# First feed-forward layer by groups of four tiles, projections written in the order of the products, the second norm's factor on gate logits and weights, experts by half units

### What is the reference?

```python
def _L0_ffn_ref(x, gamma1, Wq, bq, Wdown, bdown, Wup, bup, Wo, bo, gamma2, Wg, bg, We):
    h = _rmsnorm(x, gamma1)                                   # D 128, H 16, HD 8, L 64, E 8
    q = (h @ Wq + bq).reshape(b, t, H, HD)
    kv = ((h @ Wdown + bdown) @ Wup + bup).reshape(b, t, H, 2 * HD)
    k, v = jnp.split(kv, 2, axis=-1)
    att = jax.nn.softmax(jnp.einsum('bthd,btgd->bthg', q, k) / np.sqrt(HD), axis=-1)
    out = jnp.einsum('bthg,btgd->bthd', att, v).reshape(b, t, D)
    x = x + (out @ Wo + bo)
    h2 = _rmsnorm(x, gamma2)
    gate = jax.nn.softmax(h2 @ Wg + bg, axis=-1)
    return x + jnp.einsum('btd,edf,bte->btf', h2, We, gate)

# in the whole
h = _layernorm(x, axis=-1) * (1 + ca) + sa
x = x + ga * _L0_attn_ref(h, ...)
h = _layernorm(x, axis=-1) * (1 + cb) + sb
x = x + gb * _L0_ffn_ref(h, ...)
...                                                           # layer 1: attention, then four rounds of a mixture of experts
```

### What was edited?

- LayerNorm statistics, roots and scales go by groups of four tiles, not eight. In `heads()` VectorE standardises and modulates every group itself (`modulated`), where ScalarE standardised and GpSimd modulated the second batch.
- The weights of q, k, v are laid out anew on GpSimd in two copies (`WUX`, `WQX`): for the first tile of a pair q and k come out with the head innermost, for the second with the dimension innermost, v apart. The q bias is a row of the same matmul.
- The order of work on every engine is a new list, in which projections stand between the pairs and each group's output, norm and gate follow it.
- The second norm's factor is no longer applied to the tokens: the raw sum is transposed, and `RRM` multiplies gate logits and gate weights.
- Expert units are four experts of two tiles; each unit's banks come free when its eight additions are done. ScalarE loads its function tables by small activations ahead of need (`tables`).

```diff
                 def qkv(t):
+                    pe.wait_ge(s["f_lat_copied"], t // GT + 1)
+                    if t >= 2:
+                        pe.wait_ge(s["f_qkv_copied"], t - 1)
                     bank = 6 + t % 2
-                        mm(PS[:, bank, 0:P], hT[:, P * t:P * t + P], FW[:, 0, :], start=True, stop=False)
-                        mm(PS[:, bank, 0:P], ONES[0:1, :], FB[0:1, 0, :], start=False, stop=True)
-                        mm(PS[:, bank, P:3 * P], LT[:, P * t:P * t + P], WUP[:, :], start=True, stop=True).then_inc(s["f_qkv"], 1)
+                    mm(PS[:, bank, 0:3 * P], LT[:, P * t:P * t + P], WUX[:, t % 2, :], start=True, stop=False)
+                    mm(PS[:, bank, 0:P], hT[:, P * t:P * t + P], WQX[:, t % 2, :], start=False, stop=True).then_inc(s["f_qkv"], 1)
...
+                def out_product(g):
+                    pe.wait_ge(s["f_turned"], turn_at["o", g] + 1)
+                    bank_one("o", g)
+                    mm(PS[:, 1, :], ONES[0:1, :], FB[0:1, :].unsqueeze(1).broadcast_to([1, GT, P]), start=True, stop=False)
+                    for t in range(GT):
+                        at = 512 * g + P * t
+                        last = mm(PS[:, 1, P * t:P * t + P], hT[:, at:at + P], FW[:, 2, :], start=False, stop=t == GT - 1)
+                    last.then_inc(s["f_o"], 1)
...
+                def experts(n):
+                    k, hf = n // 2, n % 2
...
+                    if before is not None:
+                        pe.wait_ge(s["f_mix"], E0 * (before + 1))
...
+                    for i in range(2):
+                        t = 2 * k + i
+                        last = mm(PS[:, bank + i, :], hT[:, P * t:P * t + P],
                                   WEG[:, t // TB, 4 * hf:4 * hf + 4, :].rearrange("p e f -> p (e f)"), start=True, stop=True)
                     last.then_inc(s["f_y"], 1)
...
                 pe.wait_ge(s["later_loaded"], NLATER)
-                turn_h(0)
+                pe.wait_ge(s["wux_ready"], 1)
+                turn("h", 0)
                 latents(0)
-                qkv(0)
+                for t in range(4):
+                    qkv(t)
                 add_scores(0)
-                turn_h(1)
+                turn("h", 1)
                 latents(1)
-                qkv(1)
+                qkv(4)
+                qkv(5)
                 add_scores(1)
-                for p in range(4):
-                    add_scores(p + 2)
-                    add_values(p)
+                qkv(6)
+                qkv(7)
+                add_values(0)
+                add_scores(2)
+                turn("h", 2)
+                latents(2)
+                add_scores(3)
+                qkv(8)
+                qkv(9)
+                add_values(1)
...
# ScalarE
+                def root_squares(n):
+                    g = n % G
+                    act.wait_ge(*(s["f_mod"], n + 1) if n < G else (s["f_x2"], g + 1))
+                    for t in range(GT * g, GT * g + GT):
+                        last = A(XH[:, t, :], HX[:, t, :], ACT.Square, scale=D ** -0.5, accum_out=SSQ[:, t:t + 1])
+                    alink(last)
+                    A(RMS[:, GT * g:GT * g + GT], SSQ[:, GT * g:GT * g + GT], ACT.Sqrt, bias=EPS6).then_inc(s["f_rms"], 1)
...
# VectorE
+                def modulated(g):
+                    four, b = slice(GT * g, GT * g + GT), GT * g // TB
+                    dve.wait_ge(s["ln_std"], G * LNF + g + 1)
+                    link(V.reciprocal(ST1[:, four], ST3[:, four]))
+                    for t in range(GT * g, GT * g + GT):
+                        last = V.tensor_scalar(XH[:, t, :], X[:, t, :], ST4[:, t:t + 1], ST1[:, t:t + 1], ALU.subtract, ALU.mult)
+                    link(last)
+                    link(V.tensor_tensor(HX[:, four, :], XH[:, four, :], group_row(b, 2), ALU.mult))
+                    V.tensor_tensor(HX[:, four, :], HX[:, four, :], group_row(b, 1), ALU.add).then_inc(s["f_mod"], 1)
...
-                            a = q.rearrange("p (h d) -> p d h", h=H).unsqueeze(3).broadcast_to([P, HD, H, H])
-                            c = kv.rearrange("p (g e) -> p e g", g=H)[:, 0:HD, :].unsqueeze(2).broadcast_to([P, HD, H, H])
-                            V.tensor_tensor(PROD[:, 0, :].rearrange("p (d h g) -> p d h g", d=HD, h=H), a, c, ALU.mult).then_inc(s["f_a"], 1)
+                            V.tensor_tensor(PROD[:, 0, :].rearrange("p (d h g) -> p d h g", d=HD, h=H),
+                                            q.rearrange("p (d h) -> p d h", d=HD).unsqueeze(3).broadcast_to([P, HD, H, H]),
+                                            k.rearrange("p (d g) -> p d g", d=HD).unsqueeze(2).broadcast_to([P, HD, H, H]),
+                                            ALU.mult).then_inc(s["f_a"], 1)
...
+                    link(V.tensor_tensor(GW[:, t, :], lg, to3(RRM[:, t], E0), ALU.mult))
...
+                    link(V.tensor_tensor(GW3[:, t], GW3[:, t], RRM[:, t], ALU.mult))
...
+                def mixed(n):
+                    k, hf = n // 2, n % 2
+                    dve.wait_ge(s["f_y"], n + 1)
+                    for e in range(4):
+                        for i in range(2):
+                            t, m = 2 * k + i, E0 * n + 2 * e + i
+                            if m >= 2:
+                                dve.wait_ge(s["f_mix"], m - 1)
+                            V.scalar_tensor_tensor(X[:, t, :], PS[:, slots[n][0] + i, P * e:P * e + P], GW[:, t, 4 * hf + e:4 * hf + e + 1],
+                                                   X[:, t, :], ALU.mult, ALU.add).then_inc(s["f_mix"], 1)
...
                 scores(0)
+                root_inverse(2)
                 scores(1)
+                root_inverse(3)
                 shifted(0)
+                values(0)
                 scores(2)
-                values(0)
                 shifted(1)
-                for p in range(3, 7):
-                    scores(p)
-                    normalised(p - 3)
-                    values(p - 2)
-                    shifted(p - 1)
+                for p in range(1, 4):
+                    scores(p + 2)
+                    values(p)
+                    shifted(p + 1)
+                    normalised(p - 1)
...
# GpSimd, before the first maxima of attention 0
+                pool.wait_ge(s["later_loaded"], NLATER)
+                for v in range(2):
+                    def laid(ap):
+                        return ap.rearrange("p (d h) -> p h d", h=H) if v == 0 else ap.rearrange("p (h d) -> p h d", h=H)
+                    up = WUB[:, P:3 * P].rearrange("p (h e) -> p h e", h=H)
+                    Q.tensor_copy(laid(WUX[:, v, 0:P]), WUB[:, 0:P].rearrange("p (h d) -> p h d", h=H))
+                    Q.tensor_copy(laid(WUX[:, v, P:2 * P]), up[:, :, 0:HD])
+                    Q.tensor_copy(WUX[:, v, 2 * P:3 * P].rearrange("p (h d) -> p h d", h=H), up[:, :, HD:2 * HD])
+                    last = Q.tensor_copy(laid(WQX[:, v, :]), FW[:, 0, :].rearrange("p (h d) -> p h d", h=H))
+                last.then_inc(s["wux_ready"], 1)
```

More of the change, by code:

```diff
@@ L585, in heads @@
             def heads():
-                def turn(g, full):
-                    for t in range(GT * g, GT * g + GT):
[L589 to L602, removed]
@@ L628, in add_values @@
                     last.then_inc(s["f_acc_c"], 1)
[L630 to L645, removed]
@@ L657, in gates @@
+                def gates(g):
+                    pe.wait_ge(s["f_turned"], turn_at["n", g] + 1)
+                    bank_one("g", g)
+                    for t in range(GT):
+                        at = 512 * g + P * t
                         last = mm(PS[:, 1, E0 * t:E0 * t + E0], hT[:, at:at + P], WG0[:, :], start=True, stop=True)
                     last.then_inc(s["f_gate"], 1)
-                def experts(t):
-                    bank, before = slots[t]
-                    if t == 0:
+                def experts(n):
+                    k, hf = n // 2, n % 2
+                    if n == 0:
@@ L663, in experts @@
                         pe.wait_ge(s["weg_ready"], 1)
-                    if before is None:
-                        pe.wait_ge(s["f_sub"] if bank == 2 else s["f_out"] if bank == 4 else s["f_qkv_copied"], (T if bank == 6 else TB))
-                    else:
-                        pe.wait_ge(s["f_y_used"], before + 2 - before % 2)
-                    for hf in range(2):
-                        last = mm(PS[:, bank + hf, :], hT[:, P * t:P * t + P],
+                        pe.wait_ge(s["f_turned"], turn_at["n", 0] + 1)
@@ L685, in heads @@
+                qkv(14)
+                qkv(15)
+                turn("o", 0)
+                add_values(3)
+                out_product(0)
                 add_scores(6)
-                turn_out(0)
-                out_product(0)
                 add_values(4)
                 add_scores(7)
+                turn("o", 1)
+                turn("n", 0)
+                out_product(1)
                 add_values(5)
-                turn_h2(0)
```

(220 more changed lines are left out.)

280 lines of the change are left out of this document (152 added, 128 removed).

### Where does the old version spend its time?

How to read it: one execution, slowest core, us unless ns; L and a number is a source line. 1 busy time by engine, 2 the same in 40 slices (tenths; PEclk the granted TensorE clock), 3 DMA queues, 4 the chain that set the end, 5 groups by cost and what they waited for, 6 DMA issues and landing times.

```text
span 1537.1 us, 20417 instructions
## 1 busy us (share of the span) xinstructions
PE 1207.6 (79%) x6858; PEld 645.4 (42%) x6858; DVE 1116.7 (73%) x2225; ACT 871.2 (57%) x1336; POOL 246.7 (16%) x305
## 2 busy tenths in 40 slices
PE   2658888884977796573777777777859999999998
PEld 2312222222656563230111111111348777787786
DVE  5777878743479654568888888887247777877786
ACT  2426666674310112250677777777447878778786
POOL 7220000001000101020000000000022233233322
PEclk9859999996679796885899999999859999999999
DMA  6011111100000000001000100100003111221111
GB/s 182 12 34 32 37 32 38 28 8 2 1 0 0 0 1 0 0 9 29 23 21 22 28 20 23 28 15 6 5 0 81 31 56 30 55 55 29 56 34 49
DMA packets 69410, 42.86 MB, mean 28 GB/s; under 512 B 49432, under 2 KB 58460, under 8 KB 67132
## 3 DMA queue, kind: packets, MB, share of 16 engines
q1 hardware_dynamic: 69308, 41.56, 11.1%
HBM read 23.76 MB, written 1.18 MB: 16 GB/s over the span
## 4 chain that ended last, share of the span: by engine, by line
PE 54%; DVE 26%; issue 10%; ACT 7%; SPq 1%; DMA 1%; POOL 1%; DVEq 0%; ACTq 0%; POOLq 0%
PE PS L550 13%; PE PS L516 10%; DVE NMA L1148 8%; PE PS L744 5%; PE PS L746 4%; PE PS L745 4%; PE PS L531 3%; ACT HMH L1018 2%; PE PS L627 2%; ACT XH L1015 2%; DVE PROD L1206 2%; DVE X L1249 2%; PE PS L669 2%; DVE HML L1438 2%; DVE PROD L1181 1%
## 5 line engine op out<-in xcount | busy, mean ns | idle before, releaser
L871 ACT ACTIVATE PB<-PS 128x1024 f32<-128x1024 f32 (+1 forms) x448 | 415.2, 932 | 179.9 <-PE PS L531 111.8
L516 PE MATMUL PS<-KT,QT 64*128 64x512 bf16 (+3 forms) x896 | 175.4, 382 | 171.9 <-DVE NMA L1148 115.0
L1148 DVE TENSOR_REDUCE NMA<-PS 128x1 f32<-128x512 f32 x384 | 247.4, 686 | 60.8 <-PE PS L516 58.2
L1438 DVE TENSOR_TENSOR HML<-XH,HMH 128x512 fp32r<-128x512 f32 x256 | 196.2, 780 | 79.4 <-ACT HMH L1018 72.0
L550 PE MATMUL PS<-PB,VA 128*32 128x512 f32 (+3 forms) x1792 | 253.1, 563 | 0.9 <-ACT PB L871 0.5
L516 PEld LDWEIGHTS PS<-KT,QT 64*128 64x128 bf16 x896 | 50.6, 93 | 425.5 <-DVE NMA L1148 198.6
L1015 ACT ACTIVATE XH<-PS,B 128x512 f32<-128x512 f32 x256 | 184.4, 720 | 27.4 <-PE PS L746 27.4
L1018 ACT ACTIVATE HMH<-PS,B 128x512 fp32r<-128x512 f32 x256 | 185.9, 726 | 0.0
L1148 DVE TENSOR_REDUCE NMB<-PS 128x1 f32<-128x512 f32 x256 | 164.9, 686 | 10.8 <-PE PS L516 10.6
L531 PE MATMUL PS<-QT,KT 64*128 64x512 bf16 (+3 forms) x896 | 164.8, 358 | 4.2 <-ACT PB L871 3.5
L1597 POOL TENSOR_TENSOR hT<-hT,HX 128x512 f32<-128x512 f32 x64 | 95.0, 1485 | 262.8 <-DVE HX L1447 262.7
(11 more groups left out here) (233 smaller groups left out, 1644.6 us busy)
## 6 DMA issues: line engine op xcount, KB each, us to landing
CWB<-chosen SPq DMA_DIRECT2D x16, 1024.0 KB, 5.0
KT<-KP SPq DMA_DIRECT2D x192, 32.0 KB, 2.0
QT<-QP SPq DMA_DIRECT2D x192, 32.0 KB, 2.0
hT<-OT SPq DMA_DIRECT2D x64, 32.0 KB
X<-in_L_attn_x SPq DMA_DIRECT2D x2, 512.0 KB, 5.2
CSV<-in_rope SPq DMA_DIRECT2D x1, 1024.0 KB, 4.8
W<-in_L_ffn_W SPq DMA_DIRECT2D x1, 1024.0 KB, 6.6
W<-in_L_ffn_W SPq DMA_DIRECT2D x4, 256.0 KB, 7.2
```

The lines of the kernel that those rows point to most:

```text
L516: mm(PS[:, banks[a], 0:w], QT[64 * a:64 * a + 64, r, P * i:P * i + P], KT[64 * a:64 * a + 64, r, 512 * c:512 * c + w], start=True, stop=Tr ...
L871: A(PB[:, 2 * (j % 2) + half, :, q0:512], PS[:, 2 * (n % 2):2 * (n % 2) + 2, q0:512], ACT.Exp, scale=scale)\
L1148: V.tensor_reduce(dst[:, v % 2, a, i:i + 1], PS[:, bank, 0:w], AX.X, ALU.max).then_inc(s[f"mx_reduced{l}"], 1)
L1438: V.tensor_tensor(HML[:, at, :], HMF[:, f, :], HMH[:, at, :].bitcast(F32), ALU.subtract).then_inc(s["g_lo"], 1)
```

### What were the times without the change?

| what | value |
|---|---|
| median, range of 3 runs | 1543.9 us, 1542.57 to 1544.29 |
| profiled execution, its span | 1538.83 us, 1537.1 us |
| busy in the span: TensorE, VectorE, ScalarE | 79%, 73%, 57% |
| 352 to 651 us (the first feed-forward layer): TensorE, VectorE, ScalarE busy | 220.4, 181.3, 64.0 us |
| granted TensorE clock in that stretch | 0.77 |
| one squaring on ScalarE with the read of its sum, one standardising | 295 + 187 ns, 479 ns |
| sums on TensorE for a pair, mean: scores (8 matmuls of 256 columns), values (16) | 34.2 / 8, 67.6 / 8 us |
| projection of one tile to q, k, v, at the stage's start, start to start | 2.3 us |
| mixing a pair of tiles on VectorE; the wait for its experts before it, last pair | 4.24 us; 2.12 us |

### What was expected?

Between first attention and layer 1's first transposes, VectorE and TensorE take turns, neither full for most of 352 to 648 us. Terms 11 + 13 + 3 + 15 + 28 + 6 - 6 = 70 us give 1474 us, range 1452 to 1500.

### Did it help?

The kernel now needs 5.2% less time.

The kernel takes 1463.03 us (median of 4 runs, 1462.46 to 1463.67) where it took 1543.98 us: ratio 0.9478, 95% interval 0.9461 to 0.9494, 81 us faster. The profiled execution took 1463.09 us with a span of 1461.2 us, 75.9 us shorter than the span before; that profiled execution of before was itself 5 us under its median (later runs of the same kernel spread from 1539.1 to 1547.0 us), so the traces have 76 of the 81 us to explain.

The account below looks back on a forecast made before the run.

Parts of the forecast that it names:

- The start, 11 us earlier: First products after attention 0: four tiles prepared instead of eight, no ACT standardising pass; about 377 us, 11 us earlier.
- Projections between pairs, 13 us: Projections placed between the products of earlier pairs: 13 of 23 us of VectorE's waiting behind second-batch projections go.
- The layout, 3 us of 10.8: Eight products fall from 3.63 to 2.28 us, 10.8 us of VectorE; 3 counted, as TensorE's sums come near VectorE's cycle.
- Middle and tail, 15 + 28 us: 517 to 573 us: norm no longer before experts, 15 of 28 idle us; tail: half units leave only mixing, 28 of 40.
- The other norms in fours, 6 us: Norms by groups of four save 3 us each before layer 1's projections and before the last layer.
- Added work on VectorE, 6 us: Second-batch modulation, 16 small scalings and more short gate and statistics steps add 6 us to VectorE.
- Weights laid out anew on GpSimd, free: The rearranging copies fall into GpSimd's 8.7 us gap before the first maxima, at no cost.
- The way it could have ended slower: TensorE's clock sinks from 0.77 to 0.6 throughout and new waits stall both engines: about 1550 us; chance of slower 0.02.

### Why was the prediction right, and which terms were off?

The measured outcome, 1463.0 us after 1544.0, lies inside the predicted 1452 to 1500 us, 11 us under the predicted 1474.

**The main cause.** The first feed-forward stage (from the first attention's last reciprocal to the last mixing of experts) went from 297.7 to 223.7 us. VectorE's waiting in it went from 114.5 to 34.5 us, while its work rose from 183.2 to 189.2 us. The gain is idle time filled, and its largest share comes from the order of work: with the projections of a batch in a row again and nothing else undone the kernel took 1479.2 us (16.1 more), with the output products, second norm and gates by batch again 1480.9 us (17.9 more), together 34 of 81 us. Expert units of one tile, released by pairs, cost 14.2 us (1477.3 us), the factor back on the tokens 9.2 us (1472.2 us, 5.2 of it located in the stage), the old strided layout 7.0 us (1470.0 us). All five undone took 1523.6 us, 60.6 of 81 us. The remaining 20 us belong to what was not undone: norms in fours with VectorE doing its own modulation, merged biases, tables loaded ahead; the traces place them by stretch, but no run separates them.

**The start, 11 us earlier.** The forecast put the first products at 377 us; they came at 382.5 instead of 388.7, 8.1 us sooner counted from the attention's last reciprocal. The mechanism was right. Missed were two places where the first group stands behind a later one. VectorE ran the third group's statistics and the second group's modulation before it took the reciprocal that the first group's scaling needs: ScalarE's root was there at 368.9 us, the reciprocal came at 372.17 us. Then ScalarE squared the second group before it copied the first group's transposes, about 1.5 us, so TensorE waited. By these rows that is an estimated 4.8 of the 5.5 us missed; no run moved either. The rows of ScalarE and TensorE in the changed kernel:

```profile
372.38 1.28 ACT L967 ACTIVATE XH<-HX,RRM 128x128 f32<-128x128 f32 x4 [2.48 <-DVE RRM L1283]
...
377.09 1.97 PE L616 MATMUL PS<-hT,FW 128*64 128x512 f32 x2 [2.21 <-ACT hT L978]
```

**Projections between pairs, 13 us.** Too small: the third pair began 18.7 us sooner after the first. The order of projections alone was worth 16.1 us, 10.0 of them in this stretch and 4.5 before the first products.

**The layout, 3 us of 10.8.** The forecast that the product would take its sibling's 2.28 us was exact (2284 ns). The step that failed was that most of the gain would vanish because TensorE would set the pace of a pair. TensorE did get close, 57.7 of 63 us busy from 407 to 470 us, but at a granted clock of 0.94 it kept up; the forecast took a stretch with 0.85. For the fifth to seventh pair VectorE set the pace: their first products began 14.1 us apart (433.27, 447.41, 461.56 us), and 15.5 us apart with the old layout put back (436.57, 452.06, 467.57 us), the whole 1.35 us of each product. Undoing the layout cost 7.0 us. Why the old view is slow was not tested by itself: q's view changed together with k's, and no run varied the step. k came with a step of 16 words in the innermost dimension: 3634 / 2048 = 1.77 ns an element, against 2284 / 2048 = 1.12 ns with adjacent words. The Trainium skill's "Vector Engine (DVE) Microarchitecture Reference", section "Measured stream behaviour on trn2", says that a port runs at full rate only over runs of at least two adjacent words; its row for one source that hops 4 KiB at every element, of another instruction, has 1.73 ns a column instead of 1.05. The trace points the same way.

**Middle and tail, 15 + 28 us.** From the third pair's first product to the last mixing 47.1 us went, the layout's share included, so the sum of 46 with the layout's 3 was nearly right, but partly by luck, since its parts were given to the wrong causes. The middle was to gain because the second norm no longer stands before the experts and these start earlier: with that norm's factor back on the tokens the middle did not change (109.3 against 109.4 us up to the last value product), and with the output work by batch again it grew by 15.8 us, with the old layout by 5.5 us. That output work used to hold TensorE between two pairs' sums. The tail was put down to half units almost alone; of its 23.5 us they were worth 13.7 and the second norm's factor 5.6 us.

**The other norms in fours, 6 us.** Two small gains, 1.5 us before layer 1 and 2.2 us before and in the last layer, and a loss of 1.8 us at the kernel's start that was not foreseen: there the short steps of four groups ran into GpSimd's memsets (below). They lie on the chain of work that ended last, and at the attention's first `PB` step 1.65 us are already lost (51.47 us before, 53.12 after). But runs that share this start reached the reciprocal at 351.4 to 354.2 us, so the 1.8 us are hardly clear of that spread.

**Added work on VectorE, 6 us.** Undersized nearly threefold: work was 183.2 us before and 189.2 us after although 10.8 us of products went, so about 17 us were added. It cost little, since much of it stands where VectorE used to wait: it was busy 24.0 of the 29 us from 352 to 381 us, 13.6 before.

**Weights laid out anew on GpSimd, free.** Right: eight copies end by 82.5 us, and GpSimd still idles 6.75 us before the first maxima.

**The way it could have ended slower,** TensorE sinking to a clock of 0.6 throughout, did not come: over the stage the granted clock rose from 0.77 to 0.87 as TensorE's waits shrank. In the kernel before the granted clock was 0.50 (the 1.2 GHz level) from 388 to 408 us although TensorE's rows leave no gap there, and 1.00 (2.4 GHz) from 410 to 420 us; in the changed kernel it was 0.50 from 380 to 390 us, again without a gap, and 1.00 from 391 to 404 us. In both the low level lasted through the first projections, and the clock rose only within the score sums behind them, which began at 404.05 and at 386.82 us. In the changed kernel the score sums of a pair took 5.38 us across that rise and 3.62 us at the 2.4 GHz level. No run holds the clock alone, so how much of each part's gain is the clock's stays open.

### What carries over to other kernels?

Two engines that each show 60 to 75% busy over a stage may be taking turns: list the waits of the one that should be full, add them up, and find the block of the other engine's list that each wait stands behind. Splitting such a block (projections, output products, gates) and placing the pieces between the steady loop's steps gained more here (16.1 and 17.9 us) than the saving of work in the products (7.0 us). Units of shared banks should come free one by one, as small as their consumer's loop allows, and a factor per token can ride on small results instead of standing between a sum and its transpose.

### What did the runs show of the hardware?

VectorE and GpSimd hold each other up. While GpSimd multiplied into `XG`, VectorE's two value products took 5.55 us instead of 4.49, and GpSimd's own two steps 3.2 us each instead of 1.27. The two engines' timelines in the changed kernel; the GpSimd row at 494.08 us is the same work with VectorE nearly idle:

```profile
471.09 5.55 DVE L1320 TENSOR_TENSOR PROD<-SCR,QF 128x2048 f32<-128x2048 f32 x2
...
471.26 3.24 POOL L1726 TENSOR_TENSOR XG<-HX,MODR 128x512 f32<-128x512 f32 x1 [140.84 <-DVE HX L1334]
...
494.08 1.27 POOL L1726 TENSOR_TENSOR XG<-HX,MODR 128x512 f32<-128x512 f32 x1 [16.32 <-DVE HX L1334]
```

At the kernel's start a scaling of 128x4 that takes 0.17 us elsewhere took up to 2.17 us, and it ended as GpSimd's memset of 3.5 us ended. VectorE's rows and GpSimd's:

```profile
8.81 0.16 DVE L1150 TENSOR_TENSOR ST<-STAT 128x4 f32<-128x4 f32 x1
8.88 0.16 DVE L1151 TENSOR_TENSOR ST<-STAT 128x4 f32<-128x4 f32 x1
9.08 2.17 DVE L1152 TENSOR_SCALAR ST<-ST 128x4 f32<-128x4 f32 x1
...
7.71 3.50 POOL L1660 MEMSET KT<- 32x4096 bf16 x1
11.17 3.52 POOL L1661 MEMSET QT<- 32x4096 bf16 x1
```

Both agree with the Trainium skill's "SBUF — State Buffer", section "SBUF: two separate sides": the two engines share one pair of ports, held for a whole instruction, by VectorE for an op in a two-port mode, or for one with two SBUF inputs against a GpSimd op that reads. The two-input steps just before, 0.16 us each, passed the memset unhindered, as that rule has it. That the scaling ran in a two-port mode is inferred; the trace does not print the mode. In groups of eight the first norm met this once, for 0.34 us; in groups of four it met it in each of the four, for 0.7, 2.0, 1.7 and 1.7 us.
